# In-projection of a Mamba-2 layer: rows cut 128 + 64 instead of 96 + 96, the 64-row products paired on row halves

**Profile.** One profiled execution on the slowest core, in us unless ns is written; L12 is line 12 of the kernel. 1 busy time (PEld: TensorE's weight loads), 2 busy tenths in 40 slices (PEclk: granted clock), 3 DMA queues, 4 the chain that ended last, 5 costly groups with the idle time before them and its releaser, 6 DMA issues.

```text
span 126.6 us, 2483 instructions
## 1 busy us (share of the span) xinstructions
PE 116.8 (92%) x902; PEld 93.3 (74%) x902; DVE 66.1 (52%) x226; ACT 51.3 (40%) x134; POOL 39.9 (32%) x66
## 2 busy tenths in 40 slices
PE   5997899999999999998889999999999999999930
PEld 2324555977877876997667559998999999999930
DVE  1289991642798974969651867358033123201130
ACT  4144433621558999233212673005522541551300
POOL 7200000220494910001420008781754462333150
PEclk9999999999999999999999999999999999999995
DMA  3999999999999999996003002485742201100010
GB/s 66 375 396 400 348 338 294 261 327 311 316 310 300 317 291 273 294 290 180 1 15 114 0 0 53 119 77 132 165 87 42 51 17 31 47 8 0 4 45 10
DMA packets 13287, 21.23 MB, mean 168 GB/s; under 512 B 1752, under 2 KB 9290, under 8 KB 13274
## 3 DMA queue, kind: packets, MB, share of 16 engines
q1 hardware_dynamic: 11978, 18.95, 49.2%
q0 software_dynamic: 1152, 1.93, 8.5%
q10 hardware_dynamic: 144, 0.17, 0.9%
HBM read 19.51 MB, written 1.97 MB: 170 GB/s over the span
## 4 chain that ended last, share of the span: by engine, by line
PE 81%; DVE 8%; DMA 4%; issue 2%; POOL 1%; SPq 1%; ACT 0%; POOLq 0%
PE ps L1417 13%; PE ps L1404 8%; PE ps L1152 7%; PE ps L1387 6%; PE ps L1216 6%; PE ps L1408 5%; DVE arena L766 5%; PE ps L1368 5%; DMA arena<-wtok_dram 4%; PE ps L1234 4%; PE ps L1103 4%; PE ps L1376 3%; PE ps L1288 2%; PE ps L1273 2%; PE ps L1316 2%; PE ps L1202 2%
## 5 line engine op out<-in xcount | busy, mean ns | idle before, releaser
L699 ACT ACTIVATE arena<-ps,b 128x128 f32<-128x128 f32 x48 | 13.3, 375 | 27.9 <-PE ps L1408 27.9
L452 POOL TENSOR_TENSOR rstd<-var,minus_half 128x2 f32<-128x2 f32 x8 | 5.6, 699 | 45.0 <-DVE var L788 23.5
L1417 PE MATMUL ps<-w,arena 128*128 128x192 f32 x96 | 17.0, 328 | 0.0
L1072 DVE SCALAR_TENSOR_TENSOR arena<-ps,arena 128x192 f32<-128x192 f32 x8 | 3.3, 418 | 25.3 <-PE ps L1417 21.5
L1417 PEld LDWEIGHTS ps<-w,arena 128*128 128x128 f32 x96 | 15.4, 190 | 0.2
L1152 PE MATMUL ps<-arena 128*128 128x193 f32 (+1 forms) x64 | 13.1, 342 | 1.3 <-DVE arena L766 1.3
L1152 PEld LDWEIGHTS ps<-arena 128*128 128x128 f32 (+1 forms) x64 | 10.2, 189 | 5.3 <-DVE arena L766 3.8
L766 DVE SCALAR_TENSOR_TENSOR arena<-arena,vec 128x192 f32<-128x192 f32 (+1 forms) x31 | 12.5, 418 | 1.7 <-ACT arena L565 0.9
L512 POOL DMA_INDIRECT out<-arena,tok_w x8 | 8.0, 1005 | 16.7 <-DVE arena L1072 16.7
L497 POOL DMA_INDIRECT arena<-expert_rows,tok_u x8 | 7.9, 984 | 13.2 <-DVE tok_u L999 11.1
L1404 PE MATMUL ps<-xr,w1a 128*128 128x128 f32 x96 | 12.0, 275 | 0.0
(11 more groups left out here) (183 smaller groups left out, 184.7 us busy)
## 6 DMA issues: line engine op xcount, KB each, us to landing
w<-w_dram SPq DMA_DIRECT2D x9, 576.0 KB, 12.7
w1a<-w1a_dram SPq DMA_DIRECT2D x9, 384.0 KB, 11.0
arena<-wtok_dram SPq DMA_DIRECT2D x7, 480.0 KB, 7.1
w1b<-w1b_dram SPq DMA_DIRECT2D x18, 96.0 KB, 11.4
arena<-xT_dram SPq DMA_DIRECT2D x6, 256.0 KB, 8.8
win<-win_dram SPq DMA_DIRECT2D x1, 676.5 KB, 11.6
token_base<-h SPq DMA_DIRECT2D x4, 96.5 KB, 3.2
expert_rows<-u SPq DMA_DIRECT2D x1, 384.0 KB, 2.6
```

What stands on the lines that cost most here:

```text
L699: last = act.activation(hT[:, j % 2, f * P:(f + 1) * P], ps[:, l1_bank(j, f), l1_cols(f)], ACT.Gelu, bias=bias[:, f:f + 1])
L1417: last = mm(ps[:, 4 + j % 2, 0:D], hT[:, j % 2, f * P:(f + 1) * P], w2[:, expert(j), f], start=(f == 0), stop=(f == FC - 1))
```

**Timings so far.**

- median of 3 runs: 128.5 us (128.33 to 128.6)
- the profiled execution, its own time: 128.47 us
- its span in the profile: 126.6 us
- mean granted TensorE clock: 0.987 of full speed
- PE (TensorE matmuls) busy: 116.8 us, 92% of the span, 902 instructions
- DVE (VectorE) busy: 66.1 us, 52%
- ACT (ScalarE) busy: 51.3 us, 40%
- POOL (GpSimd) busy: 39.9 us, 32%
- chain that ended last: PE 81%, DVE 8%, DMA 4%, issue 2%

**Computes.**

```python
zxbcdt = u @ W_in.T                      # u: [8, 64, 192]; 384 + 512 + 6 outputs per token
z   = zxbcdt[..., :D_INNER]              # 384 columns
xBC = zxbcdt[..., D_INNER:D_INNER + CONV_DIM]          # 512 columns
dt  = softplus(zxbcdt[..., D_INNER + CONV_DIM:] + dt_bias)   # 6 columns
xBC = silu(causal_conv1d(xBC, conv_w) + conv_b)        # 4 taps per channel
x, Bm, Cm = split(xBC)
y = ssd(x * dt, A * dt, Bm, Cm) + x * D_param
y = y * silu(z)
y = y * rsqrt(mean(y * y) + 1e-5) * norm_w
return y @ W_out.T
```

**Patch.** The weights are held as rows 0 to 127 in one plane and rows 128 to 191 in another, the latter twice, on both halves of the partitions; four loads replace one. The turn of a tile becomes one transpose of 128 features and two matmuls with the identity, which put the 64 last features on both column halves of the bank. ScalarE copies 128 rows instead of 96. Each product becomes a call of 128 rows (`high`) and one of 64 (`low`), which runs on the lower or the upper row half. The calls are ordered so that two `low` calls on different row halves stand side by side, and the first `z` products are moved between the `xBC` chunks. `dt` of half 0 and one `z` product come ahead of the turn of half 1. What follows `z` is as before.

```diff
--- before.py
+++ after.py
@@ -99,7 +99,7 @@
 
         cst = sb("cst", [P, C_N])
         vec = sb("vec", [P, V_N])
-        win = sb("win", [DH, 2, 2 * DI + 2 * DS + NH])
+        win = sb("win", [P, 2, 2 * DI + 2 * DS + NH])
         wout = sb("wout", [P, DI // P, D])
         ws = sb("ws", [P, 2, QW])
         b2 = sb("b2", [P, D])
@@ -394,7 +394,10 @@
             for t in range(0, KT, 2):
                 pixels(t, 1)
             sp.dma_start(cst[:], const_d).then_inc(consts_loaded, 16)
-            sp.dma_start(win[:], win_d).then_inc(win_loaded, 16)
+            sp.dma_start(win[0:DH, 0], win_d[:, 0]).then_inc(win_loaded, 16)
+            sp.dma_start(win[DH:P, 0], win_d[0:P - DH, 1]).then_inc(win_loaded, 16)
+            for half in range(2):
+                sp.dma_start(win[half * KB:(half + 1) * KB, 1], win_d[P - DH:DH, 1]).then_inc(win_loaded, 16)
             sp.dma_start(wout[:], wout_d).then_inc(wout_loaded, 16)
             sp.dma_start(ws[:], ws_d).then_inc(router_loaded, 16)
             for q in range(QUADS):
@@ -581,7 +584,7 @@
                 act.wait_ge(u_turned, half + 1)
                 cols = HALF[half]
                 for k in range(2):
-                    act.activation(uT[0:DH, k, cols], ps[0:DH, LN1[half][k], cols], ACT.Copy).then_inc(uT_ready[half], 1)
+                    act.activation(uT[:, k, cols], ps[:, LN1[half][k], cols], ACT.Copy).then_inc(uT_ready[half], 1)
 
             first_shift(0)
             for t in range(KT):
@@ -1203,65 +1206,100 @@
                                                cols + i % 2 * P:cols + (i % 2 + 1) * P], u[:, i, part_cols], ident)
                 last.then_inc(turned, 1)
 
-            ln1_parts = (slice(0, DH), slice(DH, D))
-
-            def project_xbc(n, half):
+            def turn_doubled(half, cols):
+
+                for i in (2 * half, 2 * half + 1):
+                    pe.wait_ge(u_ready, i + 1)
+                    c = slice(cols + i % 2 * P, cols + (i % 2 + 1) * P)
+                    pe.transpose(ps[:, LN1[half][0], c], u[:, i, 0:P], ident)
+                    for r in (slice(0, KB), slice(KB, P)):
+                        last = mm(ps[r, LN1[half][1], c], u[:, i, P:D], ident, start=True, stop=True, tile_position=(0, r.start))
+                last.then_inc(u_turned, 1)
+
+            def chunk(n):
 
                 c = (n + 3) % NC4
-                cols = HALF[half]
-                if half and n < NC4 - 1:
-                    pe.wait_ge(conv_ready, n + 1)
+                return ps[:, c], slice(XC0 + c * P, XC0 + (c + 1) * P)
+
+            def gate_rows(c):
+                return ps[:, ZB[c]], slice(c * P, (c + 1) * P)
+
+            def high(part, half, start, stop):
+
+                bank, w = part
+                return mm(bank[:, HALF[half]], win[:, 0, w], uT[:, 0, HALF[half]], start=start, stop=stop,
+                          skip_group_check=True)
+
+            def low(part, half, upper, start, stop):
+
+                bank, w = part
+                r = slice(upper * KB, (upper + 1) * KB)
+                return mm(bank[:, HALF[half]], win[r, 1, w], uT[r, 1, HALF[half]], start=start, stop=stop,
+                          skip_group_check=True, tile_position=(upper * KB, 0))
+
+            def project_dt(half):
+
                 for k in range(2):
                     pe.wait_ge(uT_ready[half], k + 1)
-                    last = mm(ps[:, c, cols], win[:, k, XC0 + c * P:XC0 + (c + 1) * P], uT[0:DH, k, cols],
-                              start=(k == 0), stop=(k == 1))
-                last.then_inc(xbc_ready, 1)
-
-            def project_dt(half):
-
-                for k in range(2):
-                    pe.wait_ge(uT_ready[half], k + 1)
+                    r = slice(0, P if k == 0 else KB)
                     for i in (2 * half, 2 * half + 1):
-                        last = mm(ps[i * QW:(i + 1) * QW, 4, 0:P], win[:, k, DI:DI + QW],
-                                  uT[0:DH, k, i * P:(i + 1) * P], start=(k == 0), stop=(k == 1),
+                        last = mm(ps[i * QW:(i + 1) * QW, 4, 0:P], win[r, k, DI:DI + QW],
+                                  uT[r, k, i * P:(i + 1) * P], start=(k == 0), stop=(k == 1),
                                   skip_group_check=True, tile_position=(0, i * QW))
                 return last
-
-            def project_z(c, half):
-
-                cols = HALF[half]
-                for k in range(2):
-                    last = mm(ps[:, ZB[c], cols], win[:, k, c * P:(c + 1) * P], uT[0:DH, k, cols],
-                              start=(k == 0), stop=(k == 1))
-                if half:
-                    last.then_inc(z_ready, 1)
 
             pe.wait_ge(consts_loaded, 16)
             pe.wait_ge(csc_ready, 1)
             token_squares(1)
-            turn(0, u_ready, ln1_parts, LN1[0], u_turned)
+            turn_doubled(0, 0)
             pe.wait_ge(b1_loaded, 16)
             for f in range(FC):
                 last = pe.transpose(ps[:, 0, f * NE:(f + 1) * NE], b1r[:, f * P:(f + 1) * P], ident[0:NE, 0:NE])
             last.then_inc(b1_turned, 1)
-            pe.wait_ge(win_loaded, 16)
-            project_xbc(0, 0)
+
+            pe.wait_ge(win_loaded, 64)
+            pe.wait_ge(uT_ready[0], 1)
+            high(chunk(0), 0, True, False)
+            pe.wait_ge(uT_ready[0], 2)
             pe.wait_ge(b1_ready, 1)
-            for n in range(1, NC4):
-                project_xbc(n, 0)
-            turn(1, u_ready, ln1_parts, LN1[1], u_turned, TOKENS // 2)
+            low(chunk(0), 0, 0, False, True).then_inc(xbc_ready, 1)
+            low(chunk(1), 0, 1, True, False)
+            high(chunk(1), 0, False, True).then_inc(xbc_ready, 1)
+            high(chunk(2), 0, True, False)
+            low(chunk(2), 0, 0, False, True).then_inc(xbc_ready, 1)
+            low(chunk(3), 0, 1, True, False)
+            high(chunk(3), 0, False, True).then_inc(xbc_ready, 1)
+
+            pe.wait_ge(h_ready, TILES)
             project_dt(0)
+            high(gate_rows(1), 0, True, False)
+            turn_doubled(1, TOKENS // 2)
             project_dt(1).then_inc(dt_projected, 1)
-            project_xbc(0, 1)
+
+            pe.wait_ge(conv_ready, 1)
+            high(chunk(0), 1, True, False)
+            low(chunk(0), 1, 1, False, True).then_inc(xbc_ready, 1)
+            low(gate_rows(0), 0, 0, True, False)
             pe.wait_ge(dt_copied, 1)
             pe.transpose(ps[:, 4, P:2 * P], part[:, 0:P], ident).then_inc(dt_turned, 1)
-            project_xbc(1, 1)
-            project_xbc(2, 1)
-            project_xbc(3, 1)
-            for c in range(DC):
-                project_z(c, 0)
-            for c in range(DC):
-                project_z(c, 1)
+            pe.wait_ge(conv_ready, 2)
+            high(chunk(1), 1, True, False)
+            low(chunk(1), 1, 0, False, True).then_inc(xbc_ready, 1)
+            low(gate_rows(1), 0, 1, False, True)
+            high(gate_rows(0), 0, False, True)
+            pe.wait_ge(conv_ready, 3)
+            high(chunk(2), 1, True, False)
+            low(chunk(2), 1, 1, False, True).then_inc(xbc_ready, 1)
+            low(gate_rows(2), 0, 0, True, False)
+            high(chunk(3), 1, False, False)
+            low(chunk(3), 1, 1, False, True).then_inc(xbc_ready, 1)
+            low(gate_rows(0), 1, 0, False, False)
+            high(gate_rows(2), 0, False, True)
+            high(gate_rows(0), 1, False, True).then_inc(z_ready, 1)
+            high(gate_rows(1), 1, False, False)
+            low(gate_rows(1), 1, 1, False, True).then_inc(z_ready, 1)
+            low(gate_rows(2), 1, 0, False, False)
+            high(gate_rows(2), 1, False, True).then_inc(z_ready, 1)
 
             def segments(i):
```

**After the run.** The edit cost 2.5% of the run time.

The changed kernel takes 131.64 us (131.51 to 131.81) against 128.48 us for the kernel before: 3.2 us slower, ratio 1.0247, 95% interval 1.0229 to 1.0266. The granted clock of the profiled executions is 0.991 after and 0.987 before, so the clock is not the cause. TensorE's busy time hardly moves (117.2 us against 116.8 us). Between 31 and 60 us of the span TensorE now waits 0.48 us for the copies of the turn, 0.79 us for ScalarE's SiLU and 0.56 us for VectorE's gated products; none of the three waits stands in the kernel before.

The account below looks back on a forecast made before the run. The prediction took VectorE's convolution to be as tight as TensorE's chain, so a late convolution moves the end: about 1.0 us later, 0.1 back behind the gate, 128.5 + 0.9 = 129.4 us, range 128.3 to 130.1 us.

Parts of the forecast that it names:

- What bounds the stage: VectorE's convolution is as tight as TensorE's chain and ScalarE's last SiLU waits for it; ending about 1.0 us later.
- 0.1 in the forecast: At the sums behind the gate, 0.1 us of the convolution's delay of about 1.0 us comes back.
- The saving of the pairs: On TensorE, four paired 64-row passes of 256 columns take about 0.53 instead of 0.86 us; seven pairs save about 2.3 us.
- The doubled turn: On TensorE, eight passes at 0.072 us replace two transposes, adding about 0.35 us for each turn.
- The second half's dt: On TensorE, dt of half 1 ends near 38.3 us instead of 37.33 us, 1.0 us later.
- the sum: Next chunk's last tap loses 0.6 us; softplus and remaining taps slip 1.0 us, 0.1 returns: 128.5 + 0.9 = 129.4 us.
- The rival of the forecast: dt's slip is hidden and TensorE's chain binds: about 1.3 us come off, 127.2 us; chance of faster 0.17.

**Why the forecast had the right direction and less than a third of the size.**

The forecast was 129.4 us, 0.9 us slower; measured were 131.64 us, 3.16 us slower than 128.48 us.

**The main cause.** In the new cut the doubled turns and dt's calls take TensorE longer and the pairs save next to nothing; the new order puts the second half's turn and xBC chunks behind other work as well. So those chunks reach ScalarE and VectorE later, and TensorE ends up waiting for these two. With the new cut alone, in the old order, the kernel took 129.99 us, 1.45 us above before: dt of the second half ended 1.51 us later. With the new order alone, on the old 96-row cut, it took 130.46 us, 1.92 us above, although TensorE left z only 0.50 us later. The two add up to 3.37 us, the change of both to 3.16 us. In the changed kernel the last xBC chunk leaves TensorE at 45.59 us of the span instead of 41.36 us, and ScalarE's decays start at 53.54 us instead of 49.88 us. TensorE leaves z 1.79 us later, and then waits 0.79 us for ScalarE's SiLU and 0.56 us for VectorE ahead of the sums behind the gate.

**What bounds the stage: right but for the way.** The forecast said that VectorE's convolution and ScalarE's SiLUs behind it are as tight as TensorE, and that a late convolution moves the end. The runs bear out how tight they are: with z behind the chunks, TensorE's end of z and ScalarE's decays set the variance behind the gate to within 0.07 us of each other. In the changed kernel the decays start 3.65 us later, and at the variance 3.33 us of that was left, so 0.3 us came back there (0.1 in the forecast). But the way to the decays was another. VectorE's taps ended 2.90 us later (49.34 us instead of 46.44), and ScalarE's SiLU no longer waited for them: ScalarE was later still, by TensorE's last chunk. The direction came out only in part by the reason given, since the forecast counted the new cut as a saving on TensorE, and it costs 1.45 us by itself.

**The saving of the pairs: the term that failed.** The forecast took 0.53 us for a pair of 64-row calls of 256 columns, half of the 1.06 us that a pair of 512 columns takes elsewhere in the kernel, and so 0.33 us saved for each of seven pairs. But the 1.06 us are not all proportional to the columns: by the 0.216 us of a 256-column pass they are 0.86 us for the two calls side by side and 0.2 us for the change from full calls. At 256 columns that is 0.43 + 0.2 = 0.63 us, which is what each pair took. The full call behind a pair pays again: 0.63 us instead of 0.43 us. Pair and full call together take 1.26 us against 1.30 us for six passes in a row. So half 0 of the xBC products took 3.62 us against 3.69 us before, not 3.0 us. A pair saves 0.43 us of passes and pays two changes, 0.4 us; by that estimate seven pairs save 0.2 us, not 2.3 us. With four 64-row calls in a group the eight passes took 1.06 us and the three full calls behind them 1.49 us: the calls do run side by side, and the price stands once per change. The kernel before shows the price too, in its expert layers: the same twelve passes (L1417) take 1.95 us behind transposes and 2.15 us right behind 64-row calls.

```profile
107.95 1.95 PE ps L1417 x12
...
112.10 2.15 PE ps L1417 x12
```

The Trainium skill, TensorEngine Tiling (Array Packing), section Tiling Modes, says that changing the tiling mode drains TensorE, while separate tiles of one mode load and multiply in parallel. The trace agrees that a change of mode costs time, 0.2 us each, and that calls of one mode run side by side, eight passes in 1.06 us; whether the price is a drain, no run shows.

**The doubled turn: mis-sized.** The forecast added 0.35 us per half; measured were 0.69 us (1.17 us instead of 0.48, and 1.13 instead of 0.44). Its price came from dt's calls, which stand sixteen in a row at 0.072 us a pass; here each transpose of a full tile is followed by four half-width passes, so that each half changes the kind of call several times. The second transpose took 0.26 us instead of 0.11 us, and four half-width passes 0.37 us instead of 0.29 us; that the changes are the reason is inferred, as no run separates them from the wider passes.

**The second half's dt: right in kind, too small.** It was to end 1.0 us later, by dt of half 0, a z product and the turn in front of it and by copies that nothing covers. It ended 2.71 us later (40.04 us instead of 37.33): the first half's chunks did not end 0.4 us earlier (the forecast's own terms, 0.35 us lost and 0.66 us saved, give 0.3) but 0.64 us later, the turn took more, the first half's dt 0.68 us instead of 0.57 us, and the z product took 0.63 us instead of 0.43 us. The uncovered copy was there, 0.48 us. Taking the z products out of the xBC stretch but leaving dt of half 0 ahead of the turn gave 130.77 us, 0.78 us above the 129.99 us of the new cut in the old order.

**What the sum left out.** It stopped at dt and the next chunk, and took the remaining chunks to follow as before. Four z calls stand between those chunks. From the end of dt to the end of the last chunk passed 5.55 us instead of 4.03 us; with all z products moved behind the chunks it was about 3.65 us, and the kernel took 130.77 us instead of 131.64 us. In the changed kernel, ScalarE's last tap waits 0.70 us for that last chunk, and the table load, the SiLUs and the decays all stand behind it. The rival of the forecast, that about 1.3 us come off because TensorE binds, fell on its saving: TensorE did not leave z 1.5 us earlier but 1.8 us later (48.34 us instead of 46.54), and reached the C-B products at 49.13 us, after its wait for ScalarE.

**What to carry to other kernels.**

When a call is split so that its small part can run beside another, price the change of call as a fixed term and count the changes: a row of a longer call could not be scaled by its columns here, and a group of two at 256 columns saved next to nothing. When the calls of one engine are put in another order, follow every product that other engines are waiting for, to the last one, not only the first: z calls between the chunks held back chunks that ScalarE and VectorE needed. In this stage, which hands over from one engine to two others, the order alone cost 1.92 us with the same calls.

**What the runs showed of the hardware that was not expected.**

A change between full-array float32 calls and calls on row halves cost about 0.2 us each way (a pair 0.63 us instead of 0.43, the full call behind it 0.63 us instead of 0.43). A full call behind dt's calls on 32 columns shows the same: in the old cut with the new order a call of two passes there took 0.63 us, where two calls in a row took 0.86 us. The timeline of the weight loads (PEld) in the changed kernel shows where it may go:

```profile
33.99 0.73 PEld L1230 LDWEIGHTS ps<-uT,win 128*128 128x128 f32 x4 [0.33 <-issue]
35.05 0.30 PEld L1237 LDWEIGHTS ps<-uT,win 64*128 64x128 f32 x4 [0.33 <-issue]
```

At each of these changes PEld stands idle for 0.33 us, and the profile names nothing that it waits for ("issue"); the load starts at about the time at which the next call's first matmul is due (33.99 and 35.05 us, against 34.06 and 35.12 us in the chain), while within a run of calls of one kind the next load lies under the matmuls before it: in the run of z calls of the kernel before, the loads start at 40.98 us and the matmuls at 41.20 us. A load of 128 rows takes 0.19 us. That the load which no longer overlaps is the whole price is inferred from these times; no run separates it from the draining of the array itself.
